# Second expert layer: one region for each expert over all batches, 23 tiles, five of them beside the last router

### What does this kernel compute?

```python
# B, T, D, E, HD = 4, 512, 128, 8, 512
logits = jnp.einsum('btd,ed->bte', x, router_w)
expert_ids = jnp.argmax(softmax(logits), axis=-1)
mask = jax.nn.one_hot(expert_ids, E)
h = jnp.square(jax.nn.relu(jnp.einsum('btd,edh->ebth', x, expert_fc)))
out_e = jnp.einsum('ebth,edh->ebtd', h, expert_proj)
output = jnp.einsum('ebtd,bte->btd', out_e, mask)
x = x + output        # the x that enters the layer norm is added back
```

### What was edited?

One group of four batches takes the place of two groups of two. Every expert has one region over all batches, so at most 16 + 7 = 23 tiles are needed where there were 30. After the third batch's router, `early_slots` names five tiles that are already full (12 token tiles less 7), and `slots_done` counts how many of each expert's tiles they are; after the last router, `late_slots` names the other 18. The five full tiles stand beside the last router, no tile stands beside attention 1 of the last batch, and the 18 run at the end without a loop. The regions' ends are padded once, after the last router, instead of once for each group. Each tile has a place of its own in SBUF; those from 15 on lie in the hidden buffer of the first expert layer, `ht`. The scatter of tokens has a semaphore for each batch. The diff, cut to its core:

```diff
 NC0 = E0 * EH0 // P
 E1, EH1 = 8, 512
 NC1 = EH1 // P
-GROUPS = 2
-GB = NB // GROUPS
-GT = GB * NJ
+GROUPS = 1
+GT = NT
 SLOTS = GT + E1 - 1
 SLOT_TILES = GROUPS * SLOTS
 SP_PADS = 6
 RING = 5
-GROUP_RINGS = SLOTS // RING
-BESIDE_C, BESIDE_D = 8, 12
+FULL = (NB - 1) * NJ - (E1 - 1)
+LATE = SLOTS - FULL
...
         slot_t = sb("slot_t", [P, P])
+        slot_ht = ht[:].rearrange("p k t -> p (k t)")[:, 0:(SLOTS - OWN) * ROW].rearrange("p (s d) -> p s d", d=ROW)
+        slot_in = [slot_own[:, i] if i < OWN else slot_ht[:, i - OWN] for i in range(SLOTS)]
         hid = (qcos, qsin, qr, pn0, pt0)
...
-            pads(sp, 0, range(SP_PADS), "empty_written")
-            for i in range(SLOTS):
-                load_slots(i, i)
-            pads(sp, 1, range(SP_PADS), "empty_written")
-            for r in range(RING):
-                load_slots(SLOTS + r, r, r + 1)
-            with sp.Fori(GROUP_RINGS + 1, GROUPS * GROUP_RINGS) as h:
-                for r in range(RING):
-                    load_slots(RING * h + r, r, RING * (h - 1) + r + 1)
+            def load_slot(i):
+                at = sp.value_load(tile_row[0:1, i:i + 1], min_val=0, max_val=EMPTY_TILE)
+                if i == 0:
+                    for d in range(NB - 1):
+                        sp.wait_ge(sem[f"tokens_sorted{d}"], 16 * NJ)
+                if i == FULL:
+                    sp.wait_ge(sem["empty_written"], 16 * (1 + SP_PADS))
+                    sp.wait_ge(sem["empty_written_pool"], 16 * (E1 - SP_PADS))
+                    sp.wait_ge(sem[f"tokens_sorted{NB - 1}"], 16 * NJ)
+                sp.dma_start(slot_in[i], xs_dram[bass.ds(at, P), :]).then_inc(sem[f"slots_loaded{i}"], 16)
+            sp.wait_ge(sem["tiles_ready"], 1)
+            for i in range(FULL):
+                load_slot(i)
+            pads(sp, range(SP_PADS), "empty_written")
+            sp.wait_ge(sem["tiles_ready"], 2)
+            for i in range(FULL, SLOTS):
+                load_slot(i)
...
                 def spare(*tiles):
                     for i in tiles:
-                        if i >= 1 and (c if i < BESIDE_C else d) == NB - 1:
-                            results(i - 1, (i - 1) % RING)
+                        if d == NB - 1:
+                            results(i, i % RING)
...
-                            in_=row[:, d % 2, j], in_offset=None).then_inc(sem["tokens_sorted"], 16)
-                    if d % GB == GB - 1:
-                        pads(pool, d // GB, range(SP_PADS, E1), "empty_written_pool")
-                spare(4, 5, 6, 7, 10, 11)
+                            in_=row[:, d % 2, j], in_offset=None).then_inc(sem[f"tokens_sorted{d}"], 16)
+                    if d == NB - 1:
+                        pads(pool, range(SP_PADS, E1), "empty_written_pool")
+                spare(2, 3, 4)
             pipeline(step)
...
+                        if d == NB - 1:
                             if i == 0:
                                 act.wait_ge(sem["tiles_ready"], 1)
                                 act.wait_ge(sem["fc_loaded"], 16)
                                 slot_evac(0, 0)
-                            slot_evac(i + 1, (i + 1) % RING)
+                            if i + 1 < FULL:
+                                slot_evac(i + 1, (i + 1) % RING)
...
             pipeline(step)
...
-            for i in range(BESIDE_D, SLOTS):
+            act.wait_ge(sem["tiles_ready"], 2)
+            slot_evac(FULL, FULL % RING)
+            for i in range(FULL, SLOTS):
                 if i + 1 < SLOTS:
...
-                link(reduce(first_f[:], passed[:], ALU.add), "S")
-            def slot_rows(g):
-                tiles = slice(g * SLOTS, (g + 1) * SLOTS)
-                link(nc.vector.scalar_tensor_tensor(tile_f[:], eid_f[:], float(GROUPS * REGION), C["slot_row"][:, tiles],
+            def slot_rows(first, n, passing):
+                tiles = slice(first, first + n)
+                link(tt(past[:, 0:n], spread(C["slots"][:, 0:n], 2, E1), spread(end1[:], 1, n), ALU.is_ge), "S")
+                link(reduce(eid_f[:, 0:n], past[:, 0:n], ALU.add), "S")
+                link(tt(passed[:, 0:n], past[:, 0:n], spread(passing[:], 1, n), ALU.mult), "S")
+                link(reduce(first_f[:, 0:n], passed[:, 0:n], ALU.add), "S")
+                if first:
+                    link(nc.vector.tensor_scalar(first_f[:, 0:n], first_f[:, 0:n], done[:, 0:1], None, ALU.subtract), "S")
+                link(nc.vector.scalar_tensor_tensor(tile_f[:, 0:n], eid_f[:, 0:n], float(REGION), C["slot_row"][:, 0:n],
                                                     ALU.mult, ALU.add), "S")
-                link(nc.vector.scalar_tensor_tensor(tile_f[:], first_f[:], -float(P), tile_f[:], ALU.mult, ALU.add), "S")
-                link(nc.vector.tensor_scalar(tile_f[:], tile_f[:], float(EMPTY_TILE), None, ALU.min), "S")
-                link(nc.vector.tensor_scalar(eid_f[:], eid_f[:], float(E1 - 1), None, ALU.min), "S")
-                nc.vector.tensor_copy(tile_row[:, tiles], tile_f[:])
-                nc.vector.tensor_copy(eid[:, tiles], eid_f[:]).then_inc(sem["tiles_ready"], 1)
+                link(nc.vector.scalar_tensor_tensor(tile_f[:, 0:n], first_f[:, 0:n], -float(P), tile_f[:, 0:n],
+                                                    ALU.mult, ALU.add), "S")
+                link(nc.vector.tensor_scalar(tile_f[:, 0:n], tile_f[:, 0:n], float(EMPTY_TILE), None, ALU.min), "S")
+                link(nc.vector.tensor_scalar(eid_f[:, 0:n], eid_f[:, 0:n], float(E1 - 1), None, ALU.min), "S")
+                nc.vector.tensor_copy(tile_row[:, tiles], tile_f[:, 0:n])
+                nc.vector.tensor_copy(eid[:, tiles], eid_f[:, 0:n]).then_inc(sem["tiles_ready"], 1)
+            def early_slots():
+                link(nc.vector.tensor_scalar(whole[:], counts[:], float(P - 1), None, ALU.subtract), "S")
+                link(tt(over[:], spread(whole[:], 2, GT), spread(C["steps"], 1, E1), ALU.is_gt), "S")
+                link(reduce(ntile[:], over[:], ALU.add), "S")
+                slot_starts()
+                slot_rows(0, FULL, ntile)
+            def slots_done():
+                link(nc.vector.memset(done[:], 0.0), "S")
+                link(nc.vector.tensor_scalar(done[:, 0:E1], start1[:], -1.0, float(FULL), ALU.mult, ALU.add), "S")
+                link(tt(done[:, 0:E1], done[:, 0:E1], ntile[:], ALU.min), "S")
+                link(nc.vector.tensor_scalar(done[:, 0:E1], done[:, 0:E1], 0.0, None, ALU.max), "S")
+                link(tt(skip[:], done[:, 0:E1], done[:, 1:E1 + 1], ALU.subtract), "S")
+            def late_slots():
+                link(tt(over[:], spread(counts[:], 2, GT), spread(C["steps"], 1, E1), ALU.is_gt), "S")
+                link(reduce(ntile[:], over[:], ALU.add), "S")
+                link(tt(ntile[:], ntile[:], done[:, 0:E1], ALU.subtract), "S")
+                slot_starts()
+                link(tt(skip[:], skip[:], ntile[:], ALU.add), "S")
+                slot_rows(FULL, LATE, skip)
             def step(a, b, c, d):
...
                 if DD:
                     dve.wait_ge(sem["x_ready1"], NJ * (d + 1))
                     norm_stats(SD, d, "D", 1.0, LN_EPS, xd[:, d % 2])
-                spare(0, 8)
+                spare(0)
...
                 if DD:
                     argmax1()
                 softmax1(1)
-                spare(3, 9)
+                spare(3)
...
                 if DD:
                     ranks_out()
                     slot_places(d)
-                    if d % GB == GB - 1:
-                        slot_ends(d // GB)
                 if d == NB - 1:
-                    slot_starts()
-                    spare(10)
-                    slot_experts()
-                    spare(11)
-                    slot_rows(d // GB)
+                    slot_ends()
+                    late_slots()
+                    spare(4)
                 softmax1(2)
...
                 residual1(0)
-                if CC and DD and d % GB == GB - 1:
-                    slot_starts()
-                    slot_experts()
-                    slot_rows(d // GB)
+                if d == NB - 2:
+                    early_slots()
+                    slots_done()
                 normalise1(2)
...
             pipeline(step)
-            for i in range(BESIDE_D, SLOTS):
-                tile(i, i % RING, i // RING)
-            result(SLOTS - 1, (SLOTS - 1) % RING, (SLOTS - 1) // RING)
-            for i in range(SLOTS, SLOTS + RING):
-                tile(i, i % RING, i // RING)
-            with dve.Fori(GROUP_RINGS + 1, GROUPS * GROUP_RINGS) as h:
-                for r in range(RING):
-                    tile(RING * h + r, r, h)
-            result(SLOT_TILES - 1, RING - 1, GROUPS * GROUP_RINGS - 1)
+            result(FULL - 1)
+            for i in range(FULL, SLOTS):
+                tile(i)
+            result(SLOTS - 1)
...
-                if more:
-                    slot_transpose(i + 1, (r + 1) % RING, ring + (r + 1) // RING)
```

(145 more changed lines are left out.)

44 lines of the change are left out of this document (removed).

### Where does the old version spend its time?

The page is one execution under the profiler, slowest core; times in us unless marked ns, Lnnn a source line. Parts: engine busy times, 40 slices in busy tenths (PEclk is TensorE's granted clock), DMA queues, the critical chain, the costliest instruction groups (busy, mean ns, idle before and its releaser), DMA issues.

```text
span 282.5 us, 4329 instructions
## 1 busy us (share of the span) xinstructions
PE 228.3 (81%) x1264; PEld 161.0 (57%) x1264; DVE 162.6 (58%) x563; ACT 111.5 (39%) x210; POOL 91.5 (32%) x107
## 2 busy tenths in 40 slices
PE   0783279977999987899969998678999696999970
PEld 0362154434455762456744556455888595899960
DVE  3697740346745679377657365493866584255540
ACT  1101012332345433425423335335665354477730
POOL 4047200121301114301346025053362477145451
PEclk9998557999999999999997999999999979799996
DMA  6992000000000000000020007244010044223300
GB/s 210 414 424 114 0 0 2 0 0 0 0 2 0 2 0 2 0 0 0 2 76 0 0 19 206 71 115 112 26 62 25 5 139 131 74 79 95 81 14 0
DMA packets 9975, 17.68 MB, mean 63 GB/s; under 512 B 1857, under 2 KB 7621, under 8 KB 9698
## 3 DMA queue, kind: packets, MB, share of 16 engines
q1 hardware_dynamic: 7314, 8.18, 9.7%
q10 hardware_dynamic: 720, 5.55, 4.8%
q0 software_dynamic: 1920, 3.69, 4.1%
HBM read 12.01 MB, written 6.31 MB: 65 GB/s over the span
## 4 chain that ended last, share of the span: by engine, by line
PE 64%; DVE 20%; ACT 5%; issue 3%; POOL 3%; DMA 2%; SPq 0%; ACTq 0%; DVEq 0%; POOLq 0%
PE bank L893 56%; PE bank L903 6%; DMA pk<-pack 2%; POOL kblk L312 1%; DVE xn_c L633 1%; DVE sh L538 1%; DVE max L541 1%; DVE xn_d L633 1%; PE bank L949 1%; DVE st_B L622 1%; DVE st_A L622 1%; ACT pt L403 1%; DVE x_b L538 1%; POOL pn L368 1%; DVE xn_b L633 1%
## 5 line engine op out<-in xcount | busy, mean ns | idle before, releaser
L331 POOL DMA_INDIRECT out<-x_a x30 | 29.5, 982 | 40.4 <-DVE x_a L644 38.4
L893 PE MATMUL bank<-xt_b,w 128*128 128x512 f32 x64 | 36.4, 652 | 2.8 <-ACT oht L403 2.8
L893 PE MATMUL bank<-ht,w 128*128 128x512 f32 x64 | 33.2, 603 | 0.0
L403 ACT ACTIVATE ht<-bank,pk 128x512 f32<-128x512 f32 x32 | 21.9, 683 | 22.4 <-PE bank L893 22.3
L541 DVE TENSOR_REDUCE max<-bank 128x16 f32<-128x512 f32 x20 | 13.6, 681 | 21.9 <-PE bank L893 21.8
L381 POOL DMA_INDIRECT sorted_tokens<-row,pos x16 | 15.9, 991 | 16.9 <-DVE pos L658 12.4
L444 ACT ACTIVATE ex<-sh 128x512 f32<-128x512 f32 x16 | 10.1, 630 | 26.9 <-DVE sh L538 26.7
L893 PEld LDWEIGHTS bank<-vblk,pt 128*128 128x128 f32 x128 | 15.9, 193 | 3.5 <-ACT pt L403 2.0
L893 PEld LDWEIGHTS bank<-xt_b,w 128*128 128x128 f32 x64 | 11.6, 204 | 10.7 <-issue 7.9
L893 PE MATMUL bank<-vblk,pt 128*128 128x36 f32 x128 | 15.9, 270 | 1.6 <-ACT pt L403 1.6
L403 ACT ACTIVATE pt<-bank 128x512 f32<-128x512 f32 x20 | 11.8, 591 | 13.1 <-PE bank L903 13.1
(11 more groups left out here) (207 smaller groups left out, 510.7 us busy)
## 6 DMA issues: line engine op xcount, KB each, us to landing
slot_in<-sorted_tokens SPq DMA_DIRECT2D x30, 128.5 KB, 2.0
fc<-fc_in ACTq DMA_DIRECT2D x1, 2048.0 KB, 10.6
proj<-proj_in ACTq DMA_DIRECT2D x1, 2048.0 KB, 15.7
sorted_tokens<-empty_row SPq DMA_DIRECT2D x13, 128.5 KB
w<-w_in ACTq DMA_DIRECT2D x2, 512.0 KB, 5.7
x_a<-x_in SPq DMA_DIRECT2D x1, 768.0 KB, 7.8
cst<-consts SPq DMA_DIRECT2D x1, 695.0 KB, 6.7
pk<-pack SPq DMA_DIRECT2D x1, 577.0 KB, 5.4
```

The lines of the kernel that those rows point to most:

```text
L331: nc.gpsimd.indirect_dma_start(out=out_rows, out_offset=bass.IndirectOffsetOnAxis(ap=down[:, r, D:].bitcast(U32), axis=0), in_=down[:, r, ...
L403: nc.scalar.activation(dst, src, func, **kw).then_inc(sem[ready], 1)
L893: return nc.tensor.matmul(dst, lhsT, rhs, start=start, stop=stop)
```

### What were the times without the change?

| what | value |
|---|---|
| time, median of 3 runs (lowest to highest) | 283.25 us (283.08 to 283.62) |
| profiled execution: span, first to last instruction | 282.5 us |
| mean granted TensorE clock | 0.938 |
| TensorE matmul busy | 228.3 us (81%) |
| VectorE busy | 162.6 us (58%) |
| ScalarE busy | 111.5 us (39%) |
| GpSimd busy | 91.5 us (32%) |
| chain that ended last | TensorE 64%, VectorE 20%, ScalarE 5% of the span |
| slot loads, sorted tokens to slot_in | 30 of 128.5 KB, median 2.0 us to landing |

### What was predicted before the run?

Bounds in turn: the chain through the step before, attention sharing TensorE with eight tiles, router latency, then TensorE alone. Terms -2 - 10 + 2.5 + 6.1 - 1 = -4.4 us, from 283.25 to about 278.8 us, range 274.5 to 283.5.

### Faster or slower?

The kernel now needs 2.8% more time.

The changed kernel takes 291.5 us (median of 4 runs, 289.87 to 293.15) against 283.44 us for the kernel before, timed beside it (283.08 to 283.9): a ratio of 1.0282, 95% interval 1.0237 to 1.0327. The forecast was 278.8 us. The profiled execution of the changed kernel spans 291.4 us, at a mean granted TensorE clock of 0.869 (before: 282.5 us at 0.938). TensorE is busy for less time, 224.8 us instead of 228.3, and the kernel is longer.

The account below looks back on a forecast made before the run.

Parts of the forecast that it names:

- pos to the first late tile: Wait from the router's end to the restart of TensorE: the 13.6 us were to stay.
- The step that failed: Attention of the last batch: losing eight tiles (16 us of TensorE) cuts 34.3 us to about 24, 10 less.
- The router's step: Last router's statistics to pos: five tiles between its transposes, logits and ranks add 2.5 us.
- The row at the end: After the restart: 18 tiles instead of 15 add 6.1 us; the left-over second product gone saves 1 us.
- The bookkeeping that left the step before: Step before the last batch's attention: the first group's slot bookkeeping leaves the chain, 2 us less.
- The named way to the other side: Attention chain-limited beside the tiles saves only 5 us, pos delayed 6 us: about 287 us; slower overall had chance 0.20.

### Why was the prediction wrong?

The main cause of the measured 8 us (291.5 against 283.44) is that attention of the last batch, which was to pay for everything else by giving up eight expert tiles, became only 1.6 us shorter instead of 10: 34.27 us with the tiles, 32.70 without. Its own chain of round trips between TensorE, VectorE and ScalarE takes 25.3 us. On top of it come the new bookkeeping of the early tiles, 3.6 us, and TensorE's clock, which the tiles had kept at 1.00 and which now falls to 0.50 in two places, 2.8 and 0.9 us. So nothing pays for the three more tiles at the end, where TensorE alone sets the pace (5.6 us), and for the five tiles in the way of the last router (3.3 us). The tiles were cheap where they stood: with the same eight run behind attention in the kernel before, the time was 296.61 us, 12.7 us more than the 283.93 us of the kernel before, timed beside it; part of that is the clock, which then falls in attention too.

Step by step, prediction against the two profiled executions. x_c is the sum that opens a batch's attention, pos the tokens' places, with which the router ends:

| step | foretold us | measured us |
|---|---|---|
| bookkeeping leaves the step before the last attention (third x_c to last x_c, 35.21 to 33.82) | -2 | -1.4 |
| attention of the last batch without tiles (34.27 to 32.70) | -10 | -1.6 |
| last router's statistics to pos (9.10 to 12.42) | +2.5 | +3.3 |
| pos to the first late tile (13.60 to 14.27) | 0 | +0.7 |
| from the first late tile to the end (42.37 to 48.01) | +5.1 | +5.6 |
| before the third x_c, where nothing was changed | 0 | +2.2 |
| span | -4.4 | +8.9 |

- **The step that failed** is "What remains is attention's own latency, so I expect about 24 us: 10 less". Attention's chain alone is already longer: 25.32 us, measured with the bookkeeping replaced by two copies of constants and TensorE's first wait filled with matmuls that nobody reads, so at full clock. Without that filling it was 28.14 us: half clock in the first part costs 2.8 us. With the bookkeeping too it was 32.70 us: 3.6 us of these 4.56 are the bookkeeping itself, and 0.9 the last part of the stretch, which ran at half clock behind it (5.05 instead of 4.13 us). With the bookkeeping and five such matmuls in the first wait it was 29.81 us, so the two differences come out again, as 2.9 and 4.5 us. The bookkeeping was sized rightly, at about 20 operations of 0.2 us or more, but neither it nor the clock has a term of its own in the sum; whether the 24 us were meant to hold the bookkeeping, the prediction leaves open.
- **The clock.** TensorE waits 4.78 us for the layer norm, since no tile fills that time any more, and the granted clock is 0.50 from 185 to 195 us, even though TensorE is busy through all of the last 5 us of it. Five matmuls that nobody reads, put into this wait, held it at 1.00, shortened the stretch by 2.9 us and took the time to 289.88 us. The Trainium skill, page "TensorE: Matmul & The Clock Gate", section "Part 1: The HAM clock gate", says that the array runs at half rate by default and that activity releases it. The trace agrees in that it is at 0.50 behind the wait and at 1.00 where the wait was filled; behind the wait it came back only between 195 and 200 us (0.68 on average there).
- **The router's step** was foretold in kind, with the size 0.8 us short. With the five tiles moved behind the ranks, the time from the statistics to pos fell from 12.42 to 10.16 us, at half clock. The tiles then stand behind pos and lengthen that step from 14.27 to 17.72 us, while the row of late tiles, which begins at full clock after them, falls from 48.01 to 45.55 us. The kernel took 288.97 us.
- **The row at the end** was right in kind: about 2.0 us a tile, three tiles more, and the step was 0.5 us short in all.
- **The bookkeeping that left the step before** gave 1.4 us of the 2 foretold, and the new bookkeeping took more than twice as much back from attention's stretch.
- **The named way to the other side** came nearest in number, 287 us, but not for its reason. It had attention limited by its own chain beside the eight tiles, so that their leaving saves 5 us, and pos delayed by 6. The chain would have let 9 us go (34.27 to 25.32); that only 1.6 came of it was the bookkeeping and the clock, which it does not name, and pos was delayed by 3.3 us.

With the bookkeeping left out and the first wait filled, the kernel is at 286.17 us, ratio 1.0082 (1.004 to 1.0125), so these two do not explain all. By its trace its stretch is 9.0 us shorter than the one with eight tiles, but its router's step is 4.55 us longer than before (13.65 against 9.10), the row at the end 5.6 us and the wait between them 0.6 us. What stays open is why the clock falls a second time: with the bookkeeping left out, and with it the wait of 3.63 us, it fell as well. Inside the attention stretch that fall costs 0.9 us; what it costs in the router's step and in the wait behind it was not measured by itself.

### What carries over to other kernels?

Work that an engine does in its own waits costs only what it delays, so count it by the length of the stretch with and without it, not by its busy time: here eight tiles that took 17.65 us by themselves cost 4.5 us beside attention, or 9 us where attention without them is counted at full clock. The same work added where that engine alone sets the pace costs its full time. Before emptying a stretch, write down its chain operation by operation, with what the change adds to it, and ask what TensorE's clock will do in the waits that are left.

### What did the runs show of the hardware?

- After a wait of 4.78 us the granted clock was 0.50, and it stayed there from 190 to 195 us while TensorE was busy 5.00 of 5.00 us. Six score matmul instructions (128x512) took 4.83 us from 194.17 us on, as the clock came back (0.68 in 195 to 200 us); at a clock of 1.00, in the kernel with five extra matmuls in the first wait, they took 2.84 us.
- Small linked VectorE operations cost by their number: the 21 of the early bookkeeping took 4.4 us, 0.21 us each, on operands of 5 to 128 elements a partition. With two copies in their place, that piece of the chain was 3.6 us shorter.
